# Two PSUM banks, five passes: the order of a cross-attention kernel's score and value matmuls

## The chip, the cores and the metric

The kernel runs on one core of one Trainium2 chip. The time is device time in microseconds (us) of one execution; before the change it is 508.13 us, the median of three runs (508.02 to 508.20).

## What is computed

Two cross-attention layers, one after the other, on x of 2 x 512 x 256 with a context of 2 x 1024 x 192, all in fp32. Cut to what matters:

```python
def layer0(x, ctx):                      # one head, E = 256
    qn, kvn = layer_norm(x), layer_norm(ctx)
    q, k, v = qn @ Wq.T + bq, kvn @ Wk.T + bk, kvn @ Wv.T + bv
    attn = softmax(q @ k.T)
    return x + (attn @ v) @ Wd.T + bd

def layer1(x, ctx, mask):                # H = 8 heads of D = 256
    for each head: score = (x @ Wq) @ (ctx @ Wk).T / 16, masked; ctx_h = softmax(score) @ (ctx @ Wv)
    out = concat(ctx_h) @ Wo + x
    return layer_norm(out) * gamma + beta
```

## The kernel before

The weights of keys and queries are folded together, and so are those of values and output, so a head needs its folded queries (256 wide), the raw context as keys and values (192 wide), and a folded output matrix. The precision of fp32 comes from splitting: each operand is a rounded high part and a low part (`_hi`, `_lo`), and a product is three passes on TensorE. The context has 192 features: 128 take three passes, and the other 64 share their tile with their own low part (`_rem`), which takes two. So scores and values are five passes each.

A step is a head h (-1 for layer 0) and a tile j of 128 queries, j 0 to 3 in batch 0 and 4 to 7 in batch 1.

- `scores(h, j)`: queries stationary, keys moving, 1024 keys wide, so the output `ps_scores` is two PSUM banks of 512 columns. The loop over the five passes is outside and the loop over the two banks inside: ten matmuls of 512 columns (all on L611), each with its own weight load. The last one increments `scored`; DVE then takes the row's minimum (`neg_scores` or `probs`, L1315, L1332) and ACT the exponential (L975).
- With `task` given, the score block waits inside: for the rounded high and the low part of its queries, as ACT (`task_hi`) and DVE (`task_free`) finish them: ahead of pass 0 and 3 the high parts, ahead of pass 2 and 4 the low parts. Three blocks have this, with the tasks T_Q0, T_Q1 and T_QH; the last also waits for a piece of keys.
- `values(h, b, c)`: for batch b, two of the eight tiles of 128 keys; the values are stationary and the transposed probabilities moving, 512 queries wide. Output: `ps_o[0]` for 128 features and `ps_o[1]` for the rest, a bank each. `value_passes` (L630 to L638) is called once for each key tile: three passes into `o0`, then two into `o1`. In layer 1 the low part of the probabilities is read in blocks of 32 columns.
- `last_values`: the same for the last head's second batch, in two halves of 256 queries; the first half's output is in the two banks of `ps_scores`.
- `queries`, `folded_queries`, `absorb` (L559 to L561, L587, L588): the next head's queries and matrices, into one bank a task (`ps_task`, early also `ps_out`).
- `project` (L559 to L561, L714, L715): the output projection, 256 columns wide, five matmuls into `ps_out`; DVE adds it to `resid` (L1411).

The engines' orders are written out by hand, with semaphores between them. In a head's step j, PE does the scores of j, a task, the values of an earlier tile and a projection.

Of the kernel before, what the change touches and what calls it, by code (L numbers as in the profile page):

```python
# [33 lines left out]
KT = KEYS // P  # L34
DT = DIM // P
BANK = 512
# [41 lines left out]
def hi_before(task):  # L78

    return task - (1 if task > T_VEC else 0) - (1 if task > T_OUTB else 0)  # L80
# [42 lines left out]
def build(nc, x, context, mask, weights_a, weights_b, keys_t, vectors, rows, rows_kv, rows_q, identity, out):  # L123
# [7 lines left out]
    with ExitStack() as stack:  # L131
# [10 lines left out]
        val_hi = [sb(f"val_hi{b}", [P, KT, P], f32r) for b in range(BATCHES)]  # L142
        val_lo = [sb(f"val_lo{b}", [P, KT, P], f32r) for b in range(BATCHES)]
# [62 lines left out]
        pt_lo = [blocks(t) for t in probs_t_lo]  # L206
# [348 lines left out]
        def _(pe):  # L555
# [36 lines left out]
            def scores(h, j, task=None, keys=None):  # L592

                b, q = j // QT, slice((j % QT) * P, (j % QT + 1) * P)
                s = slot_no(h, j)
                if not (isinstance(s, int) and s == 0):
                    pe.wait_ge(min_made, s)
                passes = ((q_hi[b][:, 0, q], key_hi[b]), (q_hi[b][:, 0, q], key_lo[b]),
                          (q_lo[b][:, 0, q], key_hi[b]), (q_hi[b][:, 1, q], key_rem[b]),
                          (q_lo[b][:, 1, q], key_rem[b]))  # L600
                for i, (left, right) in enumerate(passes):
                    if task is not None:
                        if i in (0, 3):
                            pe.wait_ge(task_hi, hi_before(task) + (1 if i == 0 else 2))
                        if i in (2, 4):
                            pe.wait_ge(task_free, task + (1 if i == 2 else 2))
                    if keys is not None and i == 3:
                        pe.wait_ge(piece_split, keys + 1)
                    for half in range(2):
                        n = slice(half * BANK, (half + 1) * BANK)  # L610
                        last = pe.matmul(ps_scores[:, n], left, right[:, n],  # L611
                                         start=(i == 0), stop=(i == len(passes) - 1))
                last.then_inc(scored, 1)
# [13 lines left out]
                        last = pe.transpose(ps_turn[c][:, k * P:(k + 1) * P], src, ident[:, :])  # L627
                    last.then_inc(probs_turned, 1)

            def value_passes(o0, o1, b, kt, hi, lo, o_blocks=None):  # L630

                first, end = kt == 0, kt == KT - 1
                l0, l1 = (o0, o1) if o_blocks is None else o_blocks
                pe.matmul(o0, val_hi[b][:, kt, :], hi, start=first, stop=False)  # L634
                pe.matmul(l0, val_hi[b][:, kt, :], lo, start=False, stop=False)  # L635
                pe.matmul(o0, val_lo[b][:, kt, :], hi, start=False, stop=end)  # L636
                pe.matmul(o1, val_rem[b][:, kt, :], hi, start=first, stop=False)  # L637
                return pe.matmul(l1, val_rem[b][:, kt, :], lo, start=False, stop=end)  # L638

            def values(h, b, c):  # L640

                layer0 = isinstance(h, int) and h == -1
                if c == 0:
                    if layer0:
                        pe.wait_ge(pt_split, 2 * QT * (b + 1))
                    else:
                        pe.wait_ge(moved_split, moved_no(h, QT * b + QT - 1) + 1)
                    if not (layer0 and b == 0):

                        pe.wait_ge(o_split, 4 * h + (4 + 2 * b))  # L650
                if c == 2 and not layer0:
                    pe.wait_ge(moved_split, moved_no(h, QT * b + QT - 1) + 2)
                for kt in (2 * c, 2 * c + 1):
                    if layer0:
                        last = value_passes(ps_o[0][:, :], ps_o[1][:, :], b, kt,
                                            probs_t_hi[b][:, kt, :], probs_t_lo[b][:, kt, :])
                    else:
                        o_blocks = [o[:, :].rearrange("p (a q) -> p a q", q=32) for o in ps_o]
                        last = value_passes(ps_o[0][:, :], ps_o[1][:, :], b, kt,
                                            probs_t_hi[b][:, kt, :], pt_lo[b][:, :, kt, :], o_blocks)  # L660
                last.then_inc(valued, 1)

            def last_values(half, key_tiles):

                if key_tiles[0] == 0:

                    pe.wait_ge(pt_split, 16 + QT * (half + 1))
                    if half == 0:
                        pe.wait_ge(min_made, 8 * (HEADS + 1))
                    else:  # L670
                        pe.wait_ge(o_split, 4 * HEADS + 2)
                q, (o0, o1) = slice(half * HALF_Q, (half + 1) * HALF_Q), last_banks(half)
                for kt in key_tiles:
                    last = value_passes(o0, o1, 1, kt, probs_t_hi[1][:, kt, q], probs_t_lo[1][:, kt, q])
                if key_tiles[-1] == KT - 1:
                    last.then_inc(valued, 1)

# [1111 lines left out]
```

## Time and profile before

| | |
|---|---|
| median of 3 runs | 508.13 us |
| the profiled execution | 507.62 us |
| its span, from the first to the last instruction | 505.8 us |
| mean granted clock of TensorE, as a share of its full level | 0.995 |
| PE busy, of the span | 94%, 2424 matmuls and as many weight loads |
| DVE, ACT, POOL busy | 66%, 58%, 48% |

PE is TensorE, PEld its weight loads, DVE is VectorE, ACT is ScalarE, POOL is GpSimd and SP is SyncE. A busy time is the union of the engine's records. A matmul's record goes on after the next one has started, so the distance between two starts, not the duration, says how fast they follow one another. In a timeline a row with x2 stands for two matmuls in a row.

### The profile page before, as it was taken

To read this page: it belongs to the slowest core of one execution; us is meant where nothing else is said; L and a number is where in the kernel's file an instruction comes from. 1 tells how busy PE (TensorE), PEld (TensorE's weight loads), DVE (VectorE), ACT (ScalarE), POOL (GpSimd) and SP (SyncE) were. 2 spreads that over 40 slices of the span, in tenths; PEclk is the share of its full clock that TensorE was granted. 3 is DMA by queue.
4 is the path that set the end of the run, shared out by engine and by line. 5 is a ranking of instruction groups with operands and counts; after the bars stand their busy time and mean duration, and the time that the engine had idled before them with its cause. 6 is when DMAs were issued, how large, how long until landed. Compare 5 with 4: busy or idle time off the path is not lost.

```text
span 505.8 us, 7552 instructions
## 1 busy us (share of the span) xinstructions
PE 475.5 (94%) x2424; PEld 395.2 (78%) x2424; DVE 334.5 (66%) x681; ACT 291.4 (58%) x480; POOL 244.3 (48%) x151
## 2 busy tenths in 40 slices
PE   0989999999999999999999999999999999999992
PEld 0867787777878888888888888888888888788891
DVE  5999866566685657565856576567656765755467
ACT  4667387466665656565656665665656564656222
POOL 4636763556846362717272626363545453353004
PEclk9999999999999999999999999999999999999997
DMA  8413013758765656574747374847374745561002
GB/s 265 140 44 125 1 40 107 232 174 238 225 233 169 207 167 208 167 217 157 236 137 248 129 243 140 248 142 255 129 250 140 233 153 180 165 208 43 0 2 83
DMA packets 53974, 81.97 MB, mean 162 GB/s; under 512 B 5792, under 2 KB 43072, under 8 KB 53824
## 3 DMA queue, kind: packets, MB, share of 16 engines
q1 hardware_dynamic: 44992, 50.16, 33.7%
q10 hardware_dynamic: 8960, 31.54, 16.6%
q8 instruction: 11, 0.18, 0.1%
q14 instruction: 11, 0.09, 0.1%
HBM read 49.16 MB, written 32.51 MB: 161 GB/s over the span
## 4 chain that ended last, share of the span: by engine, by line
PE 82%; DVE 8%; ACT 3%; issue 2%; DMA 2%; POOL 1%; SPq 0%; DVEq 0%; ACTq 0%; POOLq 0%
PE ps_scores L611 30%; PE ps_o L634 6%; PE ps_o L635 6%; PE ps_o L638 6%; PE ps_o L637 6%; PE ps_o L636 6%; PE ps_task L561 3%; PE ps_task L560 3%; PE ps_task L559 3%; PE ps_out L559 2%; DMA ring<-in_weights_a 2%; PE ps_out L561 1%; PE ps_out L560 1%; PE ps_out L714 1%; PE ps_out L715 1%
## 5 line engine op out<-in xcount | busy, mean ns | idle before, releaser
L506 POOL TENSOR_TENSOR probs_t_lo<-probs_t_lo,probs_t_hi 128x1024 fp32r<-128x1024 f32 (+1 forms) x75 | 146.4, 1963 | 177.3 <-ACT probs_t_hi L987 177.1
L987 ACT ACTIVATE probs_t_hi<-probs_t_lo 128x1024 fp32r<-128x1024 f32 (+1 forms) x75 | 64.6, 880 | 33.8 <-DMA probs_t_lo<-scratch 33.3
L1302 DVE RECIPROCAL row_inv<-row_sum 128x1 f32<-128x1 f32 x72 | 11.4, 160 | 71.1 <-PE ps_scores L611 69.1
L634 PE MATMUL ps_o<-probs_t_hi,val_hi 128*128 128x512 f32 (+1 forms) x144 | 56.5, 393 | 1.4 <-issue 0.9
L635 PE MATMUL ps_o<-probs_t_lo,val_hi 128*128 128x512 f32 (+1 forms) x144 | 56.6, 393 | 0.0
L638 PE MATMUL ps_o<-probs_t_lo,val_rem 128*128 128x512 f32 (+1 forms) x144 | 56.4, 392 | 0.0
L637 PE MATMUL ps_o<-probs_t_hi,val_rem 128*128 128x512 f32 (+1 forms) x144 | 56.0, 389 | 0.0
L636 PE MATMUL ps_o<-probs_t_hi,val_lo 128*128 128x512 f32 (+1 forms) x144 | 55.9, 388 | 0.0
L1339 DVE STREAM_TRANSPOSE probs<-probs 128x1024 f32<-128x1024 f32 x30 | 37.3, 1245 | 24.8 <-ACT probs L975 24.8
L611 PE MATMUL ps_scores<-key_hi,q_hi 128*128 128x512 f32 x144 | 46.6, 404 | 2.2 <-DVE neg_scores L1315 1.7
L1339 DVE STREAM_TRANSPOSE neg_scores<-neg_scores 128x1024 f32<-128x1024 f32 x30 | 37.2, 1241 | 14.4 <-ACT neg_scores L975 14.4
L436 POOL TENSOR_TENSOR w_lo<-ring,w_hi 128x1024 fp32r<-128x1024 f32 x17 | 40.9, 2408 | 9.9 <-ACT w_hi L1067 9.9
L611 PE MATMUL ps_scores<-key_hi,q_lo 128*128 128x512 f32 x144 | 45.0, 394 | 0.0
L611 PE MATMUL ps_scores<-key_lo,q_hi 128*128 128x512 f32 x144 | 44.9, 393 | 0.0
L611 PE MATMUL ps_scores<-key_rem,q_hi 128*128 128x512 f32 x144 | 44.8, 392 | 0.0
L611 PE MATMUL ps_scores<-key_rem,q_lo 128*128 128x512 f32 x144 | 44.7, 391 | 0.0
L1332 DVE CUSTOM_DVE_ANT_0 probs<-ps_scores,mask_bias 128x1024 f32<-128x1024 f32 x32 | 38.9, 1216 | 3.2 <-PE ps_scores L611 3.2
L975 ACT ACTIVATE probs<-probs,row_min 128x1024 f32<-128x1024 f32 x30 | 34.5, 1149 | 10.1 <-DVE row_min L1332 10.1
L975 ACT ACTIVATE neg_scores<-neg_scores,row_min 128x1024 f32<-128x1024 f32 x30 | 34.4, 1148 | 9.6 <-DVE row_min L1332 9.6
L1332 DVE CUSTOM_DVE_ANT_0 neg_scores<-ps_scores,mask_bias 128x1024 f32<-128x1024 f32 x32 | 38.9, 1215 | 0.5 <-issue 0.5
L1411 DVE SCALAR_TENSOR_TENSOR resid<-ps_out,row_inv,resid 128x256 f32<-128x256 f32 x60 | 27.4, 457 | 8.2 <-PE ps_out L715 8.2
L634 PEld LDWEIGHTS ps_o<-probs_t_hi,val_hi 128*128 128x128 f32 x144 | 27.1, 188 | 7.0 <-issue 2.4
(247 smaller groups left out, 1092.6 us busy)
## 6 DMA issues: line engine op xcount, KB each, us to landing
probs_t_lo<-scratch SPq DMA_DIRECT2D x240, 128.0 KB, 3.0
scratch<-neg_scores ACTq DMA_DIRECT2D x30, 512.0 KB, 3.1
scratch<-probs ACTq DMA_DIRECT2D x30, 512.0 KB, 3.8
ring<-in_weights_a SPq DMA_DIRECT2D x9, 512.0 KB, 4.9
ring<-in_weights_b SPq DMA_DIRECT2D x9, 512.0 KB, 5.7
ring<-in_keys_t SPq DMA_DIRECT2D x4, 512.0 KB, 3.4
ctx_raw<-in_context SPq DMA_DIRECT2D x2, 768.0 KB, 9.3
ring<-in_context SPq DMA_DIRECT2D x16, 96.0 KB, 2.7
```

Source lines behind the costliest of these rows:

```text
L436: nc.gpsimd.tensor_tensor(w_lo[:, :], ring[r][:, :], w_hi[:, :].bitcast(f32), ALU.subtract)\
L506: nc.gpsimd.tensor_tensor(pt_lo[b][:, t, k, :], pt_lo[b][:, t, k, :].bitcast(f32), moved_part(j, k).bitcast(f32), ALU.subtract).then_inc(m ...
L611: last = pe.matmul(ps_scores[:, n], left, right[:, n], start=(i == 0), stop=(i == len(passes) - 1))
L634: pe.matmul(o0, val_hi[b][:, kt, :], hi, start=first, stop=False)
L635: pe.matmul(l0, val_hi[b][:, kt, :], lo, start=False, stop=False)
L636: pe.matmul(o0, val_lo[b][:, kt, :], hi, start=False, stop=end)
L637: pe.matmul(o1, val_rem[b][:, kt, :], hi, start=first, stop=False)
L638: return pe.matmul(l1, val_rem[b][:, kt, :], lo, start=False, stop=end)
L975: act.activation(dst, src, ACT.Exp, bias=row_min[:, j:j + 1], scale=-1.0, accum_out=row_sum[:, j:j + 1]).then_inc(exped, 1)
L987: act.activation(moved_part(j, k), pt_lo[b][:, t, k, :].bitcast(f32), ACT.Copy)\
L1332: dve.tensor_tensor_reduce(out=tiles[j % 2][:, :], in0=ps_scores[:, :], in1=mask_bias[:, b, :], scale=1.0, scalar=BIG, op0=ALU.add, op1=AL ...
L1339: dve.transpose(tiles[j % 2][:, :], tiles[j % 2][:, :]).then_inc(blocks_turned, 1)
```

## The change

In `scores` the loops are swapped: the five passes go into the first bank, then the same five into the second. All waits stay with the first bank's passes. In the values the function takes two key tiles together: the three passes into `o0` for both, then the two into `o1` for both. The lines behind it move by four or five (L634 to L638 become L635 to L637, L640 and L641).

```diff
-                for i, (left, right) in enumerate(passes):
-                    if task is not None:
-                        if i in (0, 3):
-                            pe.wait_ge(task_hi, hi_before(task) + (1 if i == 0 else 2))
-                        if i in (2, 4):
-                            pe.wait_ge(task_free, task + (1 if i == 2 else 2))
-                    if keys is not None and i == 3:
-                        pe.wait_ge(piece_split, keys + 1)
-                    for half in range(2):
-                        n = slice(half * BANK, (half + 1) * BANK)
+                for half in range(2):
+                    n = slice(half * BANK, (half + 1) * BANK)
+                    for i, (left, right) in enumerate(passes):
+                        if task is not None and half == 0:
+                            if i in (0, 3):
+                                pe.wait_ge(task_hi, hi_before(task) + (1 if i == 0 else 2))
+                            if i in (2, 4):
+                                pe.wait_ge(task_free, task + (1 if i == 2 else 2))
+                        if keys is not None and i == 3 and half == 0:
+                            pe.wait_ge(piece_split, keys + 1)
                         last = pe.matmul(ps_scores[:, n], left, right[:, n],
                                          start=(i == 0), stop=(i == len(passes) - 1))
...
-            def value_passes(o0, o1, b, kt, hi, lo, o_blocks=None):
+            def value_passes(o0, o1, b, key_tiles, probs_of, o_blocks=None):
...
-                pe.matmul(o0, val_hi[b][:, kt, :], hi, start=first, stop=False)
-                pe.matmul(l0, val_hi[b][:, kt, :], lo, start=False, stop=False)
-                pe.matmul(o0, val_lo[b][:, kt, :], hi, start=False, stop=end)
-                pe.matmul(o1, val_rem[b][:, kt, :], hi, start=first, stop=False)
-                return pe.matmul(l1, val_rem[b][:, kt, :], lo, start=False, stop=end)
+                for kt in key_tiles:
+                    hi, lo = probs_of(kt)
+                    pe.matmul(o0, val_hi[b][:, kt, :], hi, start=(kt == 0), stop=False)
+                    pe.matmul(l0, val_hi[b][:, kt, :], lo, start=False, stop=False)
+                    pe.matmul(o0, val_lo[b][:, kt, :], hi, start=False, stop=(kt == KT - 1))
+                for kt in key_tiles:
+                    hi, lo = probs_of(kt)
+                    pe.matmul(o1, val_rem[b][:, kt, :], hi, start=(kt == 0), stop=False)
+                    last = pe.matmul(l1, val_rem[b][:, kt, :], lo, start=False, stop=(kt == KT - 1))
+                return last
...
-                for kt in key_tiles:
-                    last = value_passes(o0, o1, 1, kt, probs_t_hi[1][:, kt, q], probs_t_lo[1][:, kt, q])
+                for n in range(0, len(key_tiles), 2):
+                    last = value_passes(o0, o1, 1, key_tiles[n:n + 2],
+                                        lambda kt: (probs_t_hi[1][:, kt, q], probs_t_lo[1][:, kt, q]))
```

On PE, the first score block of layer 0, which has waits inside (`task_free` is DVE's low part, `task_hi` ACT's high part). Before:

```order
L611 MATMUL ps_scores<-key_hi,q_hi 128x512 [waits task_hi,rest_cleared,chunk_split]
L611 MATMUL ps_scores<-key_hi,q_hi 128x512
L611 MATMUL ps_scores<-key_lo,q_hi 128x512 x2
L611 MATMUL ps_scores<-key_hi,q_lo 128x512 [waits task_free]
L611 MATMUL ps_scores<-key_hi,q_lo 128x512
L611 MATMUL ps_scores<-key_rem,q_hi 128x512 [waits task_hi]
L611 MATMUL ps_scores<-key_rem,q_hi 128x512
L611 MATMUL ps_scores<-key_rem,q_lo 128x512 [waits task_free]
L611 MATMUL ps_scores<-key_rem,q_lo 128x512
```

The same block in the changed kernel:

```order
L611 MATMUL ps_scores<-key_hi,q_hi 128x512 [waits task_hi,rest_cleared,chunk_split]
L611 MATMUL ps_scores<-key_lo,q_hi 128x512
L611 MATMUL ps_scores<-key_hi,q_lo 128x512 [waits task_free]
L611 MATMUL ps_scores<-key_rem,q_hi 128x512 [waits task_hi]
L611 MATMUL ps_scores<-key_rem,q_lo 128x512 [waits task_free]
L611 MATMUL ps_scores<-key_hi,q_hi 128x512
L611 MATMUL ps_scores<-key_lo,q_hi 128x512
L611 MATMUL ps_scores<-key_hi,q_lo 128x512
L611 MATMUL ps_scores<-key_rem,q_hi 128x512
L611 MATMUL ps_scores<-key_rem,q_lo 128x512
```

The last wait moves from the ninth matmul to the fifth; the other blocks have the same order of ten with no wait inside.

On PE, a group of value passes in a head of layer 1, behind a task. Before:

```order
L634 MATMUL ps_o<-probs_t_hi,val_hi 128x512
L635 MATMUL ps_o<-probs_t_lo,val_hi 128x512
L636 MATMUL ps_o<-probs_t_hi,val_lo 128x512
L637 MATMUL ps_o<-probs_t_hi,val_rem 128x512
L638 MATMUL ps_o<-probs_t_lo,val_rem 128x512
L634 MATMUL ps_o<-probs_t_hi,val_hi 128x512
L635 MATMUL ps_o<-probs_t_lo,val_hi 128x512
L636 MATMUL ps_o<-probs_t_hi,val_lo 128x512
L637 MATMUL ps_o<-probs_t_hi,val_rem 128x512
L638 MATMUL ps_o<-probs_t_lo,val_rem 128x512
```

In the changed kernel:

```order
L635 MATMUL ps_o<-probs_t_hi,val_hi 128x512
L636 MATMUL ps_o<-probs_t_lo,val_hi 128x512
L637 MATMUL ps_o<-probs_t_hi,val_lo 128x512
L635 MATMUL ps_o<-probs_t_hi,val_hi 128x512
L636 MATMUL ps_o<-probs_t_lo,val_hi 128x512
L637 MATMUL ps_o<-probs_t_hi,val_lo 128x512
L640 MATMUL ps_o<-probs_t_hi,val_rem 128x512
L641 MATMUL ps_o<-probs_t_lo,val_rem 128x512
L640 MATMUL ps_o<-probs_t_hi,val_rem 128x512
L641 MATMUL ps_o<-probs_t_lo,val_rem 128x512
```

The second key tile's three passes into `o0` move ahead of the first's two into `o1`; the ten instructions are the same.

## Rows read from the trace of the kernel before

**Rows 1.** The page: TensorE's busy time, and its granted clock in 40 slices.

```profile
PE 475.5 (94%) x2424; PEld 395.2 (78%) x2424; DVE 334.5 (66%) x681; ACT 291.4 (58%) x480; POOL 244.3 (48%) x151
...
PEclk9999999999999999999999999999999999999997
```

**Rows 2.** Busy times by stretch: us, PE busy (matmuls), granted clock, DMA share, GB/s.

```profile
150.00:400.00 250.00, 249.82 (x1233) 1.00 0.59 191
```

**Rows 3.** The page: the chain of waits that ended last, by line, in shares.

```profile
PE ps_scores L611 30%; PE ps_o L634 6%; PE ps_o L635 6%; PE ps_o L638 6%; PE ps_o L637 6%; PE ps_o L636 6%; PE ps_task L561 3%; PE ps_task L560 3%; PE ps_task L559 3%; PE ps_out L559 2%; DMA ring<-in_weights_a 2%; PE ps_out L561 1%; PE ps_out L560 1%; PE ps_out L714 1%; PE ps_out L715 1%
```

**Rows 4.** PE's timeline, a head's step: start us, us, instruction.

```profile
252.32 0.63 PE L611 MATMUL ps_scores<-key_hi,q_hi 128*128 128x512 f32 x2
...
254.64 0.39 PE L559 MATMUL ps_task<-xt_hi,a_hi 128*128 128x512 f32 x1
...
256.00 0.40 PE L634 MATMUL ps_o<-probs_t_hi,val_hi 128*128 128x512 f32 x1
...
258.34 0.28 PE L559 MATMUL ps_out<-b_hi,o_hi 128*128 128x256 f32 x1
```

**Rows 5.** PE's timeline, the first score block and what follows it.

```profile
23.58 0.62 PE L611 MATMUL ps_scores<-key_hi,q_hi 128*128 128x512 f32 x2
...
24.48 0.62 PE L611 MATMUL ps_scores<-key_hi,q_lo 128*128 128x512 f32 x2
...
25.39 0.64 PE L611 MATMUL ps_scores<-key_rem,q_lo 128*128 128x512 f32 x2
25.87 0.28 PE L559 MATMUL ps_out<-w_hi 128*128 128x256 f32 x1
```

**Rows 6.** PE's timeline, two stretches behind a pause: scores, and tasks.

```profile
28.93 0.63 PE L611 MATMUL ps_scores<-key_lo,q_hi 128*128 128x512 f32 x2
...
30.79 1.03 PE L627 MATMUL ps_turn<-ident,probs 128*128 128x128 f32 x8
...
77.12 0.39 PE L560 MATMUL ps_task<-xt_lo,a_hi 128*128 128x512 f32 x1
...
78.28 0.40 PE L559 MATMUL ps_out<-xt_hi,a_hi 128*128 128x512 f32 x1
...
79.43 0.39 PE L561 MATMUL ps_out<-xt_hi,a_lo 128*128 128x512 f32 x1
```

**Rows 7.** PE's groups by line, 46.9 to 54 us: busy us, mean ns, idle before.

```profile
L635 PE MATMUL ps_o<-probs_t_lo,val_hi 128*128 128x512 f32 x6 | 2.4, 394 | 0.0
L636 PE MATMUL ps_o<-probs_t_hi,val_lo 128*128 128x512 f32 x6 | 2.4, 394 | 0.0
L637 PE MATMUL ps_o<-probs_t_hi,val_rem 128*128 128x512 f32 x6 | 2.4, 394 | 0.0
```

**Rows 8.** PE's timeline, the last head's values, 256 columns wide.

```profile
483.10 0.28 PE L637 MATMUL ps_scores<-probs_t_hi,val_rem 128*128 128x256 f32 x1
...
484.46 0.28 PE L634 MATMUL ps_scores<-probs_t_hi,val_hi 128*128 128x256 f32 x1
...
490.04 0.28 PE L638 MATMUL ps_o<-probs_t_lo,val_rem 128*128 128x256 f32 x1
...
491.92 0.28 PE L559 MATMUL ps_out<-b_hi,o_hi 128*128 128x256 f32 x1
```

**Rows 9.** Timelines of DVE and PE where score blocks wait inside, [idle before <-releaser].

```profile
24.50 0.74 DVE L1390 SCALAR_TENSOR_TENSOR q_lo<-ps_task,vec,q_hi 64x512 fp32r<-64x512 f32 x1 [0.39 <-ACT q_hi L1044]
...
27.02 1.28 DVE L1315 TENSOR_SCALAR_CACHE_REDUCE neg_scores<-ps_scores,neg_shift 128x1024 f32<-128x1024 f32 x1
...
28.37 0.73 PE L611 MATMUL ps_scores<-key_hi,q_hi 128*128 128x512 f32 x2 [0.91 <-DVE neg_scores L1315]
...
81.65 0.67 DVE L1387 TENSOR_TENSOR q_lo<-ps_out,q_hi 64x512 fp32r<-64x512 f32 x1
...
82.43 0.63 PE L611 MATMUL ps_scores<-key_hi,q_lo 128*128 128x512 f32 x2
```

More of the change, by code:

```diff
@@ L628, in turn_probs @@
                     last.then_inc(probs_turned, 1)
-            def value_passes(o0, o1, b, kt, hi, lo, o_blocks=None):
-                first, end = kt == 0, kt == KT - 1
+            def value_passes(o0, o1, b, key_tiles, probs_of, o_blocks=None):
                 l0, l1 = (o0, o1) if o_blocks is None else o_blocks
-                pe.matmul(o0, val_hi[b][:, kt, :], hi, start=first, stop=False)
-                pe.matmul(l0, val_hi[b][:, kt, :], lo, start=False, stop=False)
-                pe.matmul(o0, val_lo[b][:, kt, :], hi, start=False, stop=end)
-                pe.matmul(o1, val_rem[b][:, kt, :], hi, start=first, stop=False)
-                return pe.matmul(l1, val_rem[b][:, kt, :], lo, start=False, stop=end)
+                for kt in key_tiles:
[8 more added lines that the diff above has]
+                return last
             def values(h, b, c):
@@ L652, in values @@
                     pe.wait_ge(moved_split, moved_no(h, QT * b + QT - 1) + 2)
[L653 to L660, printed above, removed]
+                key_tiles = (2 * c, 2 * c + 1)
+                if layer0:
+                    last = value_passes(ps_o[0][:, :], ps_o[1][:, :], b, key_tiles,
+                                        lambda kt: (probs_t_hi[b][:, kt, :], probs_t_lo[b][:, kt, :]))
+                else:
+                    o_blocks = [o[:, :].rearrange("p (a q) -> p a q", q=32) for o in ps_o]
+                    last = value_passes(ps_o[0][:, :], ps_o[1][:, :], b, key_tiles,
+                                        lambda kt: (probs_t_hi[b][:, kt, :], pt_lo[b][:, :, kt, :]), o_blocks)
                 last.then_inc(valued, 1)
```

## The prediction

> **What bounds the kernel.** I read four views in this order: the page's busy times and clock row, the busy times by stretch, the chain that ended last, and TensorE's own timeline.
> The page says that TensorE (PE) is busy for 475.5 of 505.8 us, and its clock row stands at 9 (90% or more) in every slice but the last, so the clock was granted at its full level where the work is [rows 1].
> The table by stretch says how full PE is where most of the time goes: from 150 to 400 us it works 249.82 of 250.00 us, at granted clock 1.00 [rows 2].
> In the chain that ended last, the score matmuls (L611) hold 30% and the five value passes (L634 to L638) 30% together [rows 3].
> So in the long middle of the kernel nothing waits for another engine. The time is the number of matmuls times the distance from the start of one to the start of the next, which I call the pace. The change keeps every matmul and its weight load, so it can act in only two ways: through the pace, or through a wait that comes at another point.
>
> **The pace, read from starts.** A PE record ends about 0.16 us after the next one has started, so durations overlap and only starts count.
> In a head's step, ten score matmuls take 254.64 - 252.32 = 2.32 us (232 ns each), six task matmuls 256.00 - 254.64 = 1.36 us (227 ns), ten value matmuls 258.34 - 256.00 = 2.34 us (234 ns) [rows 4].
> The scores change bank at every matmul, the tasks never within a task, the values at 4 of 10 (o0, o0, o0, o1, o1, and again). If the bank order set the pace, the tasks at 227 and the scores at 232 would say "changing costs 5 ns", but then the values, with fewer changes, should lie between them, and they lie above.
>
> **Does a change of bank cost anything?** Four places speak.
> First, the very first score block changes bank at each matmul and runs at the tasks' pace: eight matmuls in 25.39 - 23.58 = 1.81 us, 226 ns [rows 5]. Neither this block nor the tasks leave room for a price, and no 512-column run of the trace is quicker.
> Second, scores are slow only for a while after something else. Compare two stretches behind a pause: the task matmuls from 77.12 to 79.43 us, five into one bank and then five into another, take 2.31 us, 231 ns each; the scores from 28.93 to 30.79 us, changing bank each time, take 1.86 us for eight, 232 ns each [rows 6]. A run-in of this kind happens with and without changes of bank. I read the 232 ns of the score blocks, which follow a group of 256-column matmuls, as this run-in: about 5 ns a matmul that is no price of a bank.
> Third, layer 0's value passes: the pass before the change from o0 to o1 (L636) has a mean record of 394 ns, and the passes without a change behind them (L635, L637) have 394 too [rows 7]. A record stretches with the distance to its successor, so a price at the change would stand there.
> Fourth, the last head's values are 256 columns wide but have the same order of three and two: from 483.10 to 484.46 us twelve of them take 1.36 us, 113 ns each, half of the 226 ns of the quickest 512-column run. The same instructions run at 1.88 us for sixteen, 117.5 ns, from 490.04 to 491.92 us [rows 8]. So values do have a slower level, but the bank order is alike in both stretches and can't be what picks it.
>
> **The change, part by part.**
> *Scores, 72 blocks of ten.* They had nine changes of bank inside a block and now have one. By the four readings this is worth 0. Bounds: if all of the 5 ns over the tasks' pace were the changes, (2.32 - 2.27) x 72 = 3.6 us less; if pairs in one bank were what costs, more, worked out with the rivals.
> *Values, 68 groups of ten at 512 columns, and 8 at 256.* Changes of bank fall from 4 in 10 to 2 in 10; the moving operands come as hi, lo, hi, hi, lo, hi, hi, lo, hi, lo. Counts and shapes are the same. Worth 0; bounds: half of (2.34 - 2.27) x 68, that is 2.4 us less, and as much more.
> *Signals.* The increments of "scored" and "valued" stay on the last matmul, so nobody downstream hears earlier or later; a finished first bank isn't announced. Since both banks still close at the block's end, ACT and DVE get nothing to start early.
> *Waits.* Only three score blocks have waits inside (task T_Q0, T_Q1, T_QH). The wait for the last low part stood ahead of the ninth matmul and now stands ahead of the fifth. In the first block the fifth started at 24.48 us [rows 5], while DVE ends that low part at 24.50 + 0.74 = 25.24 us [rows 9]. So the fifth slips to about 25.3 us, and with six more at 226 ns the block's end goes from 25.87 to about 26.66 us: 0.8 us late. Queued behind it on PE are twelve absorb matmuls, then the next scores, which wait anyway for DVE's minimum: PE stood idle for 0.91 us ahead of 28.37 us, and DVE started that minimum only at 27.02 us after other work [rows 9]. With the last matmul ending near 26.8 us the 0.8 us is covered, with some 0.1 to 0.2 us to spare; without that cover it would cost 0.8. In the block at 81.42 us the fifth started at 82.43, and the low part ends at 81.65 + 0.67 = 82.32 us [rows 9]: 0 to 0.05 us. In the block at 58.86 us the operands are old. Sum of the waits: 0 (0 to 0.9).
> *A rule against the rows.* The granted clock is 1.00 through alternating score blocks, and PE idles only 0.18 us in the 250 us [rows 2]. The Trainium skill, "TensorE: Matmul & The Clock Gate", section "A second HAM failure mode: psum-queue depth-cycling", reports a kernel whose cycling through PSUM banks left PE small idle times in which the clock fell back. By it, fewer changes of bank would be faster; by this trace there is neither such idle time nor a lower clock to win back.
> **Sum:** 0 + 0 + 0. The profiled execution took 507.62 us (span 505.8) and stays there; the median of the timed runs, 508.13, is 0.5 above it, and I forecast against the median: **508.1 us**. About 0.2% (1.0 us) is what a measurement of this kernel can tell from no change.
>
> **Rivals.**
> *A: the change of bank does cost, and the trace hides it in the levels.* Then scores go to the tasks' pace (3.6 us) and values win half of their excess (2.4 us): 508.1 - 6.0 = 502.1 us; scores alone 504.5. For it: scores and values, the only runs with changes, are the slow ones of rows 4. Against it: rows 5, 6 and 8. Chance 0.12.
> *B: the values' slow level hangs on the order of operands, not of banks*, for instance on which weights load under which moving operand. I can't explain why 512-column values run at 234, and the last ones at either of two paces [rows 8], so a new order may throw them to the other level: 68 x 0.07 = 4.8 us less, 503.3 us. Against it: layer 0's five passes, with different neighbours, are all alike at 394 [rows 7]. Chance 0.07.
> *C: a pair in one bank costs (slower).* The place is each accumulation onto the bank just written. Price by the values: 0.07 us in ten with 6 such pairs, 12 ns a pair. Scores go from no such pair to 8 in a block; taken as their coming to the values' pace, 0.02 x 72 = 1.4 us; values from 6 to 8 pairs, 0.023 x 68 = 1.6 us: 511.1 us. Unhidden, 8 x 12 ns x 72 = 6.9 us more on the scores would give 516.6. It decides from the point where grouped scores no longer fall to 227. Against it: tasks of six in one bank at 227 [rows 4]. Chance 0.08.
> *D: small shifts.* The run-in lasts a matmul or two longer or shorter, or the first block's 0.8 us isn't covered: up to 1.5 us either way. Beyond the 1.0 us: chance 0.02 faster, 0.04 slower.
> That the program doesn't do what it says isn't likely: the order of the built kernel shows it plainly.
>
> **How the numbers follow.** Forecast 0.67 (within 1.0 us). Faster: A 0.12 + B 0.07 + D 0.02 = 0.21. Slower: C 0.08 + D 0.04 = 0.12. For the range I leave out most of C and the full size of A and B, and keep their partial sizes (scores alone in A, half of B) and D: 504.5 to 509.9 us.
>
> **What the profile of the changed kernel would show.** Right: score blocks of 2.31 to 2.32 us behind a projection, values of 2.34 to 2.35 us, span near 505.8 us; the fifth score matmul of the first block starting near 25.3 us, and the next scores still near 28.4 us. Wrong by A: score blocks near 2.27 us. Wrong by B: value groups near 2.27 with score blocks as they were. Wrong by C: score blocks of 2.34 us or more, and the six matmuls into o0 slower than the four into o1.

## The result, and the profile after

| | before | after |
|---|---|---|
| median, us | 508.60 (12 runs, 507.71 to 509.56) | 507.27 (12 runs, 506.24 to 508.04) |
| ratio after / before | | 0.9976, 95% interval 0.9967 to 0.9984 |
| profiled execution, us | 507.62, span 505.8 | 506.70, span 504.9 |

The kernel is faster by about 1.2 us by the ratio, 0.24% (0.16 to 0.33%; the two medians lie 1.33 us apart): just past the 1.0 us that the prediction called a difference.

The page of the changed kernel: busy times, clock row, and the chain that ended last.

```profile
PE 475.2 (94%) x2424; PEld 395.6 (78%) x2424; DVE 334.4 (66%) x681; ACT 291.6 (58%) x480; POOL 244.2 (48%) x151
...
PEclk9999999999999999999999999999999999999997
...
PE ps_scores L611 29%; PE ps_o L635 6%; PE ps_o L641 6%; PE ps_o L636 6%; PE ps_o L640 6%; PE ps_o L637 6%; PE ps_task L561 3%; PE ps_task L560 3%; PE ps_task L559 3%; PE ps_out L559 2%; DMA ring<-in_weights_a 2%; PE ps_out L560 1%; PE ps_out L561 1%; PE ps_turn L627 1%; PE ps_out L720 1%
```

And its 150 to 400 us by stretch: length, PE busy (matmuls), granted clock, DMA share, GB/s.

```profile
150.00:400.00 250.00, 249.76 (x1240) 1.00 0.60 193
```

Beside [rows 1 to 3] nothing has changed in kind. PE is as full as it was and the clock is granted at its full level, but a few more matmuls fit into the same 250 us, 1240 against 1233. What changed is the pace.

Where the 1.2 us are: the first score matmul of the same step, the first of five heads and the last, in the changed kernel,

```profile
160.23 0.40 PE L611 MATMUL ps_scores<-key_hi,q_hi 128*128 128x512 f32 x1
...
407.00 0.40 PE L611 MATMUL ps_scores<-key_hi,q_hi 128*128 128x512 f32 x1
```

and in the kernel before.

```profile
159.82 0.63 PE L611 MATMUL ps_scores<-key_hi,q_hi 128*128 128x512 f32 x2
...
407.63 0.63 PE L611 MATMUL ps_scores<-key_hi,q_hi 128*128 128x512 f32 x2
```

246.77 us against 247.81: 1.04 us less over five heads of eight steps, 26 ns a step. Ahead of that the profiled run of the changed kernel is 0.41 us late, since its first score block began later (below); behind it the rest wins another 0.3.

One step of it, the one of [rows 4], on PE's timeline (start in us, duration, line, operation, shapes).

```profile
252.38 0.40 PE L611 MATMUL ps_scores<-key_hi,q_hi 128*128 128x512 f32 x1
...
254.67 0.39 PE L559 MATMUL ps_task<-xt_hi,a_hi 128*128 128x512 f32 x1
...
256.03 0.40 PE L635 MATMUL ps_o<-probs_t_hi,val_hi 128*128 128x512 f32 x1
...
258.37 0.28 PE L559 MATMUL ps_out<-b_hi,o_hi 128*128 128x256 f32 x1
...
258.94 0.40 PE L611 MATMUL ps_scores<-key_hi,q_hi 128*128 128x512 f32 x1
```

Scores 2.29 us (2.32 in [rows 4]), task 1.36 (1.36), values 2.34 (2.34), projection 0.57. The page shows two decimals; the records hold nanoseconds, and there each matmul's distance to the next start reads as follows, for the projection and the score block that begin at 258.34 us before and 258.37 after:

```
          projection (5)                scores (10)                                 
before    120 116 117 118 117 = 588     235 234 236 224 230 236 229 232 230 228 = 2314
after     118 117 114 113 114 = 576     232 236 228 233 230 227 227 227 226 227 = 2293
```

The values hand over slightly earlier, the projection falls to 114 in its third matmul and 113 in its fourth, and the score block is back at 227 after five matmuls instead of ten. These are not new numbers: the old block's run-in ends in the same way within 2 ns (236 229 232 230 228). The block enters the same run-in four matmuls later, and 235 + 234 + 236 + 224 - 4 x 227 = 21 ns is what it saves.

The first score block, where the wait moved (compare [rows 5] and [rows 9]; in brackets PE's idle time and what ended it):

```profile
23.94 0.40 PE L611 MATMUL ps_scores<-key_hi,q_hi 128*128 128x512 f32 x1
...
24.88 0.50 PE L611 MATMUL ps_scores<-key_rem,q_hi 128*128 128x512 f32 x1
25.65 0.50 PE L611 MATMUL ps_scores<-key_rem,q_lo 128*128 128x512 f32 x1 [0.28 <-DVE q_lo L1395]
...
27.15 0.28 PE L559 MATMUL ps_out<-w_hi 128*128 128x256 f32 x1
...
28.72 0.50 PE L611 MATMUL ps_scores<-key_hi,q_hi 128*128 128x512 f32 x1
```

This block began 0.36 us later than in the trace before (23.94 against 23.58), ahead of anything that the change touches. Taken from its own start, the fifth matmul stands at 25.29 on the old clock, the block takes 3.21 us instead of 2.29, and the next scores stand at 28.36 (28.37 before). Behind the wait the next start comes 0.34 us later and not 0.23.

### The profile page after: what moved, and what is told of

It reads as the page before. It is cut to its first block, busy times and chain, and to the rows that moved or that the text cites. A ratio compares the mean times of both kernels' runs of the same rounds, so it can differ in the third digit from the quotient of the medians.

```text
span 504.9 us, 7552 instructions
## 1 busy us (share of the span) xinstructions
PE 475.2 (94%) x2424; PEld 395.6 (78%) x2424; DVE 334.4 (66%) x681; ACT 291.6 (58%) x480; POOL 244.2 (48%) x151
## 4 chain that ended last, share of the span: by engine, by line
PE 80%; DVE 8%; ACT 4%; DMA 3%; issue 2%; SPq 1%; POOL 1%; DVEq 0%; ACTq 0%
PE ps_scores L611 29%; PE ps_o L635 6%; PE ps_o L641 6%; PE ps_o L636 6%; PE ps_o L640 6%; PE ps_o L637 6%; PE ps_task L561 3%; PE ps_task L560 3%; PE ps_task L559 3%; PE ps_out L559 2%; DMA ring<-in_weights_a 2%; PE ps_out L560 1%; PE ps_out L561 1%; PE ps_turn L627 1%; PE ps_out L720 1%
## 5 line engine op out<-in xcount | busy, mean ns | idle before, releaser
L611 PE MATMUL ps_scores<-key_hi,q_hi 128*128 128x512 f32 x144 | 57.9, 402 | 1.4 <-DVE neg_scores L1320 1.0
L635 PE MATMUL ps_o<-probs_t_hi,val_hi 128*128 128x512 f32 (+1 forms) x144 | 56.7, 393 | 1.5 <-issue 0.9
L611 PE MATMUL ps_scores<-key_rem,q_lo 128*128 128x512 f32 x144 | 56.5, 393 | 0.3 <-DVE q_lo L1395 0.3
L611 PE MATMUL ps_scores<-key_lo,q_hi 128*128 128x512 f32 x144 | 56.7, 394 | 0.0
L611 PE MATMUL ps_scores<-key_rem,q_hi 128*128 128x512 f32 x144 | 56.6, 393 | 0.0
L611 PE MATMUL ps_scores<-key_hi,q_lo 128*128 128x512 f32 x144 | 56.5, 392 | 0.0
L641 PE MATMUL ps_o<-probs_t_lo,val_rem 128*128 128x512 f32 (+1 forms) x144 | 56.4, 393 | 0.0
L640 PE MATMUL ps_o<-probs_t_hi,val_rem 128*128 128x512 f32 (+1 forms) x144 | 55.9, 389 | 0.0
L637 PE MATMUL ps_o<-probs_t_hi,val_lo 128*128 128x512 f32 (+1 forms) x144 | 55.7, 387 | 0.0
L635 PEld LDWEIGHTS ps_o<-probs_t_hi,val_hi 128*128 128x128 f32 x144 | 27.2, 189 | 7.2 <-issue 2.4
L611 PEld LDWEIGHTS ps_scores<-key_hi,q_hi 128*128 128x128 f32 x144 | 27.1, 188 | 7.3 <-DVE neg_scores L1320 2.3
```

What stands on the lines that cost most here:

```text
L611: last = pe.matmul(ps_scores[:, n], left, right[:, n], start=(i == 0), stop=(i == len(passes) - 1))
L635: pe.matmul(o0, val_hi[b][:, kt, :], hi, start=(kt == 0), stop=False)
L637: pe.matmul(o0, val_lo[b][:, kt, :], hi, start=False, stop=(kt == KT - 1))
L640: pe.matmul(o1, val_rem[b][:, kt, :], hi, start=(kt == 0), stop=False)
L641: last = pe.matmul(l1, val_rem[b][:, kt, :], lo, start=False, stop=(kt == KT - 1))
```

## The experiments

For each kernel I summed the distances between starts over every block from 150 to 435 us (46 steps), in ns; the table gives the commonest sums with the number of steps that have them. Ten matmuls at the fastest pace seen, 226.7, are 2267.

| kernel | value group (10) | projection (5) | score block (10), mean | ratio to before |
|---|---|---|---|---|
| before | 2345-2346 (21), 2342 (7) | 587-588 (26) | 2313-2314 (37), 2314 | |
| after | 2336-2337 (21), 2342-2343 (11) | 576-577 (28) | 2293-2294 (31), 2299 | 0.9976 |
| e1 scores only | 2345-2346 (23) | 587-588 (30) | 2313-2314 (41), 2312 | 0.9995 |
| e2 values only | 2336-2337 (23) | 576-577 (30) | 2293-2294 (35), 2298 | 0.9968 |
| e3 old operands, new banks | 2345-2346 (23) | 587-588 (29) | 2313-2314 (41), 2313 | 1.0000 |
| e4 new operands, old banks | 2336-2337 (24) | 576-577 (29) | 2293-2294 (31), 2297 | 0.9959 |
| e5 probabilities moved 64 bytes | 2319-2320 (24) | 593-594 (41) | 2294-2295 (42), 2293 | 0.9959 |
| e6 flat low part, old order | 2333-2334 (23) | 590 (33) | 2330 (33), 2319 | one run |
| e7 flat low part, new order | 2333-2334 (23) | 590 (34) | 2330 (34), 2320 | one run |
| e8 low part first | 2345 (23) | 591-593 (41) | 2330 (26), 2322 | 1.0013 |
| e9 new order, pads | 2321-2323 (24) | 590-592 (35) | 2287-2288 (23), 2291 | 0.9951 |
| e10 old order, pads | 2319-2325 (35) | 570 (23) | 2293-2294 (46), 2293 | 0.9940 |
| e11 keys moved 64 bytes | 2336-2343 (34) | 576-577 (30) | 2324-2325 (30), 2328 | 1.0013 |
| e12 probabilities moved 32 bytes | 2337-2338 (23) | 583-589 | 2293-2294 (24), 2277 (17), 2286 | one run |

**The two halves alone: e1_scores_only, e2_values_only.** e1 takes only the first hunk of the diff (the loops of `scores`), e2 only the others (`value_passes` and its callers).

> Scores in the new order (one bank, then the other), values as before. Theory 'the values set it up' (the run-in of a score block is the tail of what the value group and the projection before it left; the score order itself costs and gives nothing): score blocks behind a projection stay at 2.31 us, ratio to before 0.999 to 1.001. Rival 'the score order does it' (bank changes inside the score block lengthen its run-in): score blocks fall to 2.29 us as in the changed kernel, ratio 0.9975 to 0.9985.

Measured: 508.69 us, ratio 0.9995 (0.9986 to 1.0005).

> Values in the new order (two key tiles together), scores as before. Theory 'the values set it up': value groups at 2.337 us, score blocks at 2.29 us although they still change bank at every matmul, span about 1 us below before, ratio 0.997 to 0.9985. Rival 'the score order does it': value groups a little shorter, score blocks at 2.31 us, ratio 0.9985 to 1.000.

Measured: 507.20 us, ratio 0.9968 (0.9955 to 0.9981). One score block of e1 and of e2, by its first row and that of the absorb matmuls behind it; first e1,

```profile
166.19 0.40 PE L611 MATMUL ps_scores<-key_hi,q_hi 128*128 128x512 f32 x1
...
168.51 0.28 PE L559 MATMUL ps_task<-w_hi 128*128 128x256 f32 x1
```

then e2.

```profile
166.09 0.63 PE L611 MATMUL ps_scores<-key_hi,q_hi 128*128 128x512 f32 x2
...
168.38 0.28 PE L559 MATMUL ps_task<-w_hi 128*128 128x256 f32 x1
```

2.32 us with the new score order, and 2.29 with the old one (x2: the banks still alternate) behind the new value order. The gain appears in the score blocks and is caused in the values. All of it belongs to the second half of the change.

**Banks or operands: e3_old_operands_new_banks, e4_new_operands_old_banks.** The change in the values does two things at once. In both kernels `scores` is as before; e3 keeps the old order of operands and picks the bank by the position, e4 the reverse; both thus write some of the products into the wrong bank:

```diff
+                    for left, low in ((val_hi, 0), (val_hi, 1), (val_lo, 0), (val_rem, 0), (val_rem, 1)):
+                        bank = 0 if n < 6 else 1
```

```diff
+                order = [(kt, left, low) for kt in key_tiles for left, low in ((val_hi, 0), (val_hi, 1), (val_lo, 0))]
+                order += [(kt, val_rem, low) for kt in key_tiles for low in (0, 1)]
+                for kt, left, low in order:
+                    bank = (0, 0, 0, 1, 1, 0, 0, 0, 1, 1)[n]
```

> Values only, scores as before. The ten value matmuls read their operands in the order of before (hi, lo, hi, rem hi, rem lo for one key tile, then the other), but the first six write into o0 and the last four into o1, so some of the 64-feature products land in the wrong bank: the output is not the reference's. It tells operand order from bank order. Theory 'operand order': as before, value groups 2.346 us, score blocks 2.31 us. Rival 'bank order': as the changed kernel, value groups 2.337 us, score blocks 2.29 us.

Measured: 508.50 us, ratio 1.0000 (0.9989 to 1.0011).

> Values only, scores as before. The operands come in the order of the change (three passes of both key tiles, then two of both), but the banks change as before (three o0, two o1, three o0, two o1), so the output is not the reference's. Theory 'operand order': as the changed kernel, value groups 2.337 us, score blocks 2.29 us. Rival 'bank order': as before, 2.346 and 2.31 us.

Measured: 506.80 us, ratio 0.9959 (0.9947 to 0.9972). With the table this is clean on both sides: new banks and old operands leave every block sum where it was, old banks and new operands bring all three sums of the changed kernel. The bank order is worth nothing that these runs can tell, in the scores (e1) and in the values (e3).

**Why the order of operands matters: e6_flat_old, e7_flat_new, e8_low_first.** In layer 1 the low part is read in blocks of 32 columns (`pt_lo`, 16 blocks), in layer 0 as a flat row. e6 (old order) and e7 (new order) read it flat in layer 1 too, and so multiply the low parts of the wrong columns; e8 is the changed kernel with low ahead of high under each weight.

```diff
-                                            probs_t_hi[b][:, kt, :], pt_lo[b][:, :, kt, :], o_blocks)
+                                            probs_t_hi[b][:, kt, :], probs_t_lo[b][:, kt, :])
```

```diff
-                    pe.matmul(o0, val_hi[b][:, kt, :], hi, start=(kt == 0), stop=False)
-                    pe.matmul(l0, val_hi[b][:, kt, :], lo, start=False, stop=False)
+                    pe.matmul(l0, val_hi[b][:, kt, :], lo, start=(kt == 0), stop=False)
+                    pe.matmul(o0, val_hi[b][:, kt, :], hi, start=False, stop=False)
```

> The kernel before, but layer 1's value passes read the low part of the probabilities as 512 columns in a row and not in 16 blocks of 32, which takes the wrong columns: the output is not the reference's. Theory 'the blocked reads are what makes the order matter': value groups go to layer 0's 2.333 us, and score blocks end up at one value that the next run, with the new order, has too. Rival 'the order of weights matters': value groups 2.33 to 2.35, score blocks 2.31 here and 2.29 there.

Measured: 508.77 us, one run (span 507.0).

> The changed kernel with the same contiguous (wrong) reads of the low part. Theory 'the blocked reads are what makes the order matter': value groups, projections and score blocks as in the kernel before with contiguous reads, within 2 ns a block. Rival 'the order of weights matters': score blocks 2.29 us against 2.31 there.

Measured: 509.22 us, one run (span 507.4). The single times can't tell the two apart; the block sums can, and they are the same: 2333, 590, 2330. With flat reads the order of operands does nothing to them. So it acts through the place of the blocked reads among the ten. What about a blocked read matters isn't separated: in the built programs it also begins elsewhere, 128 bytes further on (modulo 256) for an odd key tile than for an even one, and the flat read doesn't. The flat group itself is 12 ns shorter than the blocked one, and the score block behind it 17 ns longer: what one block wins, the next gives back.

> The changed kernel with the low part ahead of the high part under each weight: lo, hi, hi, lo, hi, hi, lo, hi, lo, hi, so that a contiguous read stands last in the group; the sum is the same. Theory 'the place of the blocked reads within the group sets how the next blocks start': value groups and score blocks change together, and with a contiguous read last at least as many score blocks run at 2.29 us or below, ratio 0.996 to 0.998. Rival 'grouping two key tiles is what helped': as the changed kernel, value groups 2.337 and score blocks 2.29, ratio 0.997 to 0.9985.

Measured: 509.13 us, ratio 1.0013 (1.0003 to 1.0024). The banks and the groups of six and four are those of the change; swapping the two neighbours under each weight loses all its gain and a little more, where 0.996 to 0.998 was expected. Whether an order helps is thus not to be read off the order. What can be read off is that the kernels with these addresses use one and the same run-in, within 2 ns, and differ in where they enter it. A score block near 259 us in three of them, ns between starts:

```
e8        240 238 233 236 224 231 236 228 233 231 = 2330
before    235 234 236 224 230 236 229 232 230 228 = 2314
after     232 236 228 233 230 227 227 227 226 227 = 2293
```

The sums come in steps for that reason (2330, 2313, 2293, 2277), and a difference of 2 or 3 ns in the block ahead can go with far more in the next: in e6 a projection of 587 or 588 is followed by 2276 or 2277 (seven steps), and one of 590 by 2330 (33 steps). What state of PE and its weight load carries this from block to block stays open. Next to these records, the weight load of the first projection matmul starts 232 ns ahead of it before the change and 235 after; that is all the trace shows.

**The slow level of the values: e5_pad64, e9_pad_probs_only, e10_old_order_padded, e12_pad32, e11_keys_off64.** Layer 0's values run at 233 in long streams that have no run-in left, and the new order left them there. One group of ten before,

```profile
90.76 0.39 PE L634 MATMUL ps_o<-probs_t_hi,val_hi 128*128 128x512 f32 x1
...
92.86 0.40 PE L638 MATMUL ps_o<-probs_t_lo,val_rem 128*128 128x512 f32 x1
```

and one in the changed kernel, first and last matmul:

```profile
91.21 0.39 PE L635 MATMUL ps_o<-probs_t_hi,val_hi 128*128 128x512 f32 x1
...
93.31 0.40 PE L641 MATMUL ps_o<-probs_t_lo,val_rem 128*128 128x512 f32 x1
```

2.10 us for nine distances in both, 233 ns each. The addresses in the built programs differ in one thing: `probs_t_*` (and `o_hi`, `o_lo`) begin at 64 past a multiple of 256 bytes within a partition, the values and all operands of the scores and tasks at 128. The edits move tensors and leave every instruction's shape and order alone (pads of 16 floats are 64 bytes):

```diff
+        sb("pad", [P, 16])
         probs_t_hi = [sb("probs_t_hi0", [P, KT, QUERIES], f32r)]
```

is e5, on the changed kernel; e12 has `[P, 8]` there. e9 (changed kernel) and e10 (kernel before) have that pad and three more:

```diff
+            sb("pad3", [P, 16], on=early)
             xn = sb("xn", [P, BATCHES * QT, DIM], on=early)
...
+        sb("pad1", [P, 16])
         o_hi, o_lo = sb("o_hi", [P, 2, QUERIES], f32r), sb("o_lo", [P, 2, QUERIES], f32r)
+        sb("pad2", [P, 16])
         probs_t_lo.append(sb("probs_t_lo1", [P, KT, QUERIES], f32r))
```
e11 (changed kernel) has one ahead of `key_hi` and one ahead of `val_hi`.

> The changed kernel with a tensor of 64 bytes a partition put ahead of the transposed probabilities, so that these and o_hi, which start 64 bytes past a multiple of 128 bytes in every partition, start on one, as the keys, queries and values do. Theory 'the values' slow level is the address': value groups fall from 2.337 us to 2.27 us, 68 x 0.07 us = about 4.7 us less than the changed kernel, ratio to before 0.987 to 0.990. Rival 'the address is nothing to TensorE': value groups stay at 2.337, ratio 0.997 to 0.9985.

Measured: 506.71 us, ratio 0.9959 (0.9945 to 0.9974). Layer 0's values in e5, three group starts:

```profile
90.61 0.39 PE L636 MATMUL ps_o<-probs_t_hi,val_hi 128*128 128x512 f32 x1
...
91.29 0.39 PE L636 MATMUL ps_o<-probs_t_hi,val_hi 128*128 128x512 f32 x1
...
92.88 0.39 PE L636 MATMUL ps_o<-probs_t_hi,val_hi 128*128 128x512 f32 x1
```

92.88 - 90.61 = 2.27 us for ten, 227 each. 64 bytes of unused memory take 3% off these matmuls. That part of the expectation came out; the 4.7 us did not: 0.6 us came by the medians (506.71 against 507.27), 0.9 by the ratios (0.9959 against 0.9976). Only layer 0's eight groups of ten went to 227, some 0.5 us. Layer 1's, with their blocked reads, fell from 2337 to 2319 and not to 2270, and the projections became slower, 593 against 577, so that a step of the middle takes 6.168 us against 6.169. The last head's 256-column values became slower too; more on both below.

> As the run with 64 bytes ahead of the transposed probabilities, but o_hi and o_lo stay 64 bytes past a multiple of 128 bytes (a pad on either side of them). Theory 'two streams, two places': value groups 2.32 us and score blocks 2.29 us as there, and the projections, whose weights are o_hi and o_lo, come back from 593 ns to 577 to 588 ns, because weights and moving operand no longer both start on a multiple of 128 bytes; ratio to before 0.993 to 0.9965. Rival 'the projections' pace is set by the blocks before them': they stay at 593, ratio 0.9945 to 0.9975.

Measured: 506.30 us, ratio 0.9951 (0.9934 to 0.9968). The projections were expected back at 577 to 588 and stayed at 590 to 592 in most steps, so their pace isn't set by where the outputs `o_hi` lie alone. The pads put `probs_t_lo1` at 0 past a multiple of 256 and the other three at 128, and the second batch's values then show both levels in one stream:

```profile
91.37 0.39 PE L639 MATMUL ps_o<-probs_t_hi,val_hi 128*128 128x512 f32 x1
91.59 0.40 PE L640 MATMUL ps_o<-probs_t_lo,val_hi 128*128 128x512 f32 x1
91.83 0.39 PE L641 MATMUL ps_o<-probs_t_hi,val_lo 128*128 128x512 f32 x1
92.05 0.39 PE L644 MATMUL ps_o<-probs_t_hi,val_rem 128*128 128x512 f32 x1
92.28 0.40 PE L645 MATMUL ps_o<-probs_t_lo,val_rem 128*128 128x512 f32 x1
92.52 0.39 PE L644 MATMUL ps_o<-probs_t_hi,val_rem 128*128 128x512 f32 x1
```

Behind a low pass the next start is 0.24 us away (234 ns), behind a high pass 0.22 to 0.23 (226 or 227). The theory that a multiple of 128 bytes is enough falls with this: 0 is one too.

> The kernel before (old order of scores and values) with the same pads. Theory 'the order acts only through the blocked reads': it still matters, by the run-ins: value groups 2.32 to 2.34 us, and score blocks at another level than with the new order, ratio within 0.003 of the run with the new order. Rival 'with the operands in place the order is nothing': groups, projections and score blocks within 3 ns a block of the run with the new order, the same ratio within 0.001.

Measured: 505.65 us, ratio 0.9940 (0.9920 to 0.9960). The old order with the pads is faster than both kernels of this case, by 0.6% against the one before, and with these pads the new order has no advantage left (0.9951, the intervals overlap; from 150 to 435 us a step of e10 is 13 ns the shorter).

> The changed kernel with a tensor of 32 bytes a partition ahead of the transposed probabilities, so that they start 96 bytes past a multiple of 128 bytes. It tells what the place has to be. Theory 'a multiple of 128 bytes': any other start is slow, so layer 0's value matmuls stay near 233 ns (ten in 2.33 us) and layer 1's groups near 2.34 us or more, span near 505 us. Rival 'only 64 is bad, or the offset to the weights': layer 0's at 227 ns and layer 1's near 2.32 us, span near 504 us.

Measured: 507.31 us, one run. With the probabilities at 96, in layer 0:

```profile
91.13 0.40 PE L636 MATMUL ps_o<-probs_t_hi,val_hi 128*128 128x512 f32 x1
...
93.47 0.40 PE L636 MATMUL ps_o<-probs_t_hi,val_hi 128*128 128x512 f32 x1
```

Ten in 2.34 us: slow as before. By itself this would fit a multiple of 128 bytes too, the theory that e9 refutes.

> The changed kernel with the six key tensors moved to 64 bytes past a multiple of 128 bytes, everything else left at its offset. Theory 'a moving operand that starts there is slower': score matmuls settle at 233 ns and not at 227, score blocks go from 2.29 to about 2.33 us, 72 x 0.04 = 2.9 us more than the changed kernel, ratio to before 1.001 to 1.004. Rival 'the values' level has another cause': score blocks stay at 2.29 us, ratio 0.997 to 0.9985.

Measured: 509.54 us, ratio 1.0013 (0.9999 to 1.0027). The keys now begin at 192 and their weights, the queries, at 0. The score matmuls, 227 before once run in, now stay at 231 and 236 in turn, and the block loses its fast end (2324 instead of 2293). This kernel also moved pairs that I had not aimed at, and they say the most. Its values have the probabilities at 192 and the weights at 0, and are slow (ten from 47.14 us on in the same pattern of 233 and 234). Its tasks have both operands at 0, and are fast:

```profile
21.93 0.39 PE L562 MATMUL ps_out<-xt_lo,a_hi 128*128 128x512 f32 x1
22.16 0.39 PE L563 MATMUL ps_out<-xt_hi,a_lo 128*128 128x512 f32 x1
22.38 0.39 PE L561 MATMUL ps_task<-xt_hi,a_hi 128*128 128x512 f32 x1
22.61 0.39 PE L562 MATMUL ps_task<-xt_lo,a_hi 128*128 128x512 f32 x1
22.84 0.39 PE L563 MATMUL ps_task<-xt_hi,a_lo 128*128 128x512 f32 x1
```

22.84 - 21.93 = 0.91 us for four, 227 each. So 0 is slow under weights at 128 (e9, e10) and fast under weights at 0. The long 512-column streams with flat reads fit one rule, start addresses in a partition modulo 256 bytes:

| moving operand | weights | ns between starts | where |
|---|---|---|---|
| 128 | 128 | 227 | scores and tasks before, values in e5, first batch in e10 |
| 0 | 0 | 227 | tasks in e11 |
| 64 | 128 | 233 | values before and after |
| 96 | 128 | 233 (231 and 235 in turn) | values in e12 |
| 192 | 0 | 233 | values and scores in e11 |
| 0 | 128 | 234 | second batch's low passes in e9 |

Fast where the two begin at the same place, slow where they don't. The rule was read off after the runs; the line of 0 and 0 rests on e11's streams alone (tasks near 21 and 77 us), and no run was made to try the rule. In both fast pairs the common place is a multiple of 128, so whether two operands that both begin at 64 are fast is open. And one stream is slower than its pairs: in e10 the second batch's values take 2310 and 2306 ns for ten from 84.10 us on, where six high passes at 227 and four low ones at 234 make 2296; from 91.01 us on the same instructions take 2294. Later in e11 the same tasks follow slow scores and take 1380 ns for six instead of 1360, which is again the run-in.

At 256 columns the same rule does not hold, and it may be the other way round. The last head's values and the projections where twenty of their matmuls follow one another (near 67, 98 and 486 us), ns between starts:

| | moving | weights | last head's values | projections |
|---|---|---|---|---|
| before, after | 64 (values), 128 (projection) | 128, 64 | 113 in one stretch, 118 in another | 113 in some, 118 in others |
| e5 | 128 | 128 | 120 throughout | 120 |
| e9, e10 | 128 and 0 (values), 128 | 128, 192 | mostly 116 to 120 | 113 in some, 118 in others |

In e5 the last head's values take back some of the gain: 80 matmuls at 120 instead of 113 to 118, some 0.4 us. What picks between 113 and 118 is open; it isn't the addresses, which are the same for both.

## Why the prediction was right or off, point by point

- **"Scores, 72 blocks of ten ... this is worth 0": held.** e1 measures 0.9995. The whole of rival A (502.1, or 504.5 for the scores alone) is out, and so is C (511.1): neither a change of bank nor a pair in one bank has a price here. The reading that carried it was that score blocks are slow by a run-in and not by their banks; the table of e8, before and after shows that run-in at three entry points.
- **"Values ... Worth 0": this is the step that failed.** The banks of the values are worth 0 (e3), the order of the moving operands is not (e4): 5.6 ns in the value group, 6.5 in the projection and 14.7 in the score block, means over 46 steps, 27 ns a step (26 by the distance of the score blocks). The prediction wrote "counts and shapes are the same" and costed the move at nothing. It had found the run-in, but took its length as fixed.
- **Rival D was the case**, "the run-in lasts a matmul or two longer or shorter", up to 1.5 us either way; it is 1.2 us, with four matmuls instead of one or two. It was given 0.02 on the faster side, which was far too little for a mechanism that the trace showed at work in every step.
- **Rival B was half right.** The slow level of the values is real and could be removed (e5), and the order of operands did matter. But the order didn't move that level: layer 0's values stay at 233 in the changed kernel, as the argument from [rows 7] had it. The level is a matter of addresses.
- **The waits held.** The fifth matmul was to start "near 25.3" and stands at 25.29 from the block's old start; the 0.8 us late were 0.92, since behind the wait one distance was 338 ns and not 226, and fully covered, with the next scores at 28.36 against "near 28.4". The block at 81.42 us (81.81 in the changed kernel) takes 2.44 us instead of 2.39: 0.05, the upper end of what was given for it.
- **The clock rule.** The Trainium skill, "TensorE: Matmul & The Clock Gate", section "A second HAM failure mode: psum-queue depth-cycling", reports a kernel that paid for cycling through banks with its clock, and read as a rule it would have the alternating banks cost clock here too. Here the granted clock is 1.00 in the middle of both kernels, so the trace does not agree with it for this stream, and e1 and e3 find nothing to win.
- **The marks.** Of the marks for "right", values of 2.34 to 2.35 us came out, the score blocks of 2.31 to 2.32 did not (2.29), nor the span near 505.8 (504.9).

Forecast 508.1 us, measured 507.27 beside a kernel before that read 508.60 in the same comparison. That the number came within 1.0 us is in part luck: the forecast was no change from 508.13, the kernel before then read 0.47 us higher, and the change itself took off 1.2 to 1.3.

## What to carry to other kernels

Where PE is full, read its pace from starts to the nanosecond and compare block sums, not records: a block's time can be set by the block ahead of it. A reordering that keeps counts and shapes still isn't worth 0 when a run-in is visible; give it both signs, and try two or three orders rather than argue for one. If long streams of equal matmuls run at two levels 3% apart, compare the start addresses of the moving operand and the weights before touching the order: here four pads of 64 bytes on the old order (e10) were worth 3.0 us, against 1.2 for the change.

## What the runs showed of the hardware

- 512-column matmuls with their own weight loads and flat reads run at 226.7 ns between starts at best and at 233.3 at the second level, both within the kernel before and within the changed one, at granted clock 1.00. The Trainium skill, "TensorE: Matmul & The Clock Gate", section "Back-to-back issue gap", gives a formula by which an isolated one would take about 216 ns at this clock, and a measured 131 or so in a sustained stream; no stream here comes near the second, and the first is 5% short of the best.
- The second level goes with the operands' places: the same start modulo 256 bytes for moving operand and weights is fast at 512 columns (128 and 128, 0 and 0: 227 ns), and the four unequal pairs tried are slow (233 to 234). The Trainium skill, "SBUF — State Buffer", section "Operand start alignment", asks that an operand start at a multiple of its element's size, which it calls a matter of legality and not of speed; every place tried here meets that, and they differ by 3% in pace.
- A blocked read of 16 x 32 columns doesn't cost a fixed sum: a group of ten with four of them takes 2337 or 2345 ns by their place, against 2333 flat, and the score block behind it 2293, 2313 or 2330.
- The run-in behind a pause or a narrower group is one fixed series of distances (235 233 236 224 231 236 228 233 231 227), entered at different points, to within 2 ns; it is seen where both operands have the same place, and streams with unequal places don't settle at 227 at all. It is the same in the scores, in the tasks of e11 near 77 us and in the first value group of e9.
